# A graph network's gathered edges in 262 equal spans of nodes, with the passes written out

**Trace summary.** The page is one execution under the profiler, slowest core; times in us unless marked ns, Lnnn a source line. Parts: engine busy times, 40 slices in busy tenths (PEclk is TensorE's granted clock), DMA queues, the critical chain, the costliest instruction groups (busy, mean ns, idle before and its releaser), DMA issues.

```text
span 1651.1 us, 33669 instructions
## 1 busy us (share of the span) xinstructions
PE 1445.3 (88%) x7514; PEld 1017.0 (62%) x7514; DVE 1373.4 (83%) x4576; ACT 1193.8 (72%) x2905; POOL 986.4 (60%) x1014
## 2 busy tenths in 40 slices
PE   6400999999999977999999998999999999996775
PEld 3200677777777766788888875555555555555564
DVE  7838698888888857888888883999999999987787
ACT  6874355555555545788888885898888888876877
POOL 5000776766777727777777755766666666625443
PEclk9755999999999987999999999999999999998998
DMA  8799899999999956999999987999976666648998
GB/s 305 297 310 380 262 352 349 342 314 288 283 285 281 286 192 203 337 375 363 343 297 302 297 283 254 291 287 297 291 224 180 181 181 178 180 144 300 410 399 327
DMA packets 226452, 472.59 MB, mean 286 GB/s; under 512 B 37304, under 2 KB 39026, under 8 KB 226368
## 3 DMA queue, kind: packets, MB, share of 16 engines
q1 hardware_dynamic: 197680, 412.79, 70.3%
q0 software_dynamic: 28688, 58.89, 14.6%
HBM read 283.30 MB, written 188.24 MB: 286 GB/s over the span
## 4 chain that ended last, share of the span: by engine, by line
PE 58%; POOL 16%; DMA 9%; issue 7%; DVE 6%; ACT 4%; SPq 0%; ACTq 0%; DVEq 0%; POOLq 0%
POOL gath L904 15%; PE bank L1657 10%; PE bank L1649 10%; PE bank L1764 5%; PE bank L1751 5%; PE bank L1639 5%; PE bank L1757 5%; PE bank L1753 5%; PE bank L1756 5%; DMA XP<-room 4%; ACT room L1135 3%; PE bank L1749 2%; DMA out_y<-room 2%; DVE gath L1516 1%; DVE oh_hi L1186 1%
## 5 line engine op out<-in xcount | busy, mean ns | idle before, releaser
L904 POOL DMA_INDIRECT gath<-XP,ROWI x294 | 301.2, 1024 | 185.6 <-DMA XP<-room 67.4
L904 POOL DMA_INDIRECT gath<-MT,ROWI x294 | 305.4, 1039 | 172.7 <-issue 88.6
L904 POOL DMA_INDIRECT gath<-G,ROWI x294 | 279.9, 952 | 115.9 <-issue 88.1
L1005 ACT ACTIVATE room<-bank,b_sb 128x512 f32<-128x512 f32 x196 | 124.0, 684 | 156.6 <-PE bank L1649 156.6
L1657 PEld LDWEIGHTS bank<-w_sb,room 128*128 128x128 f32 x1568 | 190.3, 192 | 46.4 <-issue 46.4
L1657 PE MATMUL bank<-w_sb,room 128*128 128x128 f32 x1568 | 190.7, 275 | 0.0
L1649 PE MATMUL bank<-room,w_sb 128*128 128x512 f32 x392 | 184.2, 592 | 0.0
L1688 PE MATMUL bank<-gath,onehot 128*128 128x128 f32 x980 | 139.7, 292 | 21.5 <-DMA gath<-G,ROWI 19.6
L1034 ACT ACTIVATE room<-room,st_m,st_r 128x128 f32<-128x128 f32 x384 | 157.0, 481 | 0.0
L1013 ACT ACTIVATE room<-bank,DINV 128x128 f32<-128x128 f32 x392 | 111.8, 368 | 58.2 <-PE bank L1657 58.2
L1780 PE MATMUL bank<-ident,room 128*128 128x128 f32 x784 | 110.7, 293 | 47.6 <-ACT room L1135 42.4
(11 more groups left out here) (230 smaller groups left out, 3247.1 us busy)
## 6 DMA issues: line engine op xcount, KB each, us to landing
MT<-room SPq DMA_DIRECT2D x98, 260.0 KB, 3.8
XP<-room SPq DMA_DIRECT2D x49, 512.0 KB, 5.1
room<-in_xT SPq DMA_DIRECT2D x98, 256.0 KB, 3.3
room<-DQ SPq DMA_DIRECT2D x98, 256.0 KB, 4.8
G<-room SPq DMA_DIRECT2D x98, 256.0 KB, 5.0
OWN<-room SPq DMA_DIRECT2D x98, 256.0 KB
room<-OWN SPq DMA_DIRECT2D x98, 256.0 KB
YT<-room SPq DMA_DIRECT2D x98, 256.0 KB, 4.0
```

Of the source, the lines that this page charges most:

```text
L904: nc.gpsimd.indirect_dma_start(gath[k][:, w, 0:width], None, rows, bass.IndirectOffsetOnAxis(ap=ROWI[:, at:at + 1], axis=0)).then_inc(land ...
L1005: last = nc.scalar.activation(rows[k], bank[2 + 2 * k + h][:], ACT.Relu, bias=b1_sb[:, h:h + 1])
```

**Starting point.**

- time, median of 3 runs: 1654.95 us (1650.62 to 1656.64)
- span of the profiled execution: 1651.1 us
- TensorE busy: 1445.3 us, 88%
- VectorE busy: 1373.4 us, 83%
- ScalarE busy: 1193.8 us, 72%
- GpSimd busy: 986.4 us, 60%
- GpSimd, gathers of the three passes: 301.2, 279.9 and 305.4 us, 294 each
- DMA moved: 472.59 MB, mean 286 GB/s

**Computes.**

```python
def gcn_conv(x, W, b, src, dst):
    h = x @ W
    deg = segment_sum(ones(E), dst) + 1.0
    dinv = rsqrt(deg)
    agg = segment_sum(h[src] * (dinv[src] * dinv[dst])[:, None], dst)
    return agg + h * (dinv * dinv)[:, None] + b

y = x + gcn_conv(relu(gcn_conv(x, W1, b1)), W2, b2)      # 128 -> 256 -> 128
x = layernorm(y)

xs, xd = x[src], x[dst]
att = sigmoid(xs @ W_att[:d] + xd @ W_att[d:] + b_att)
aggregated = segment_sum((xs @ W_msg + b_msg) * att, dst)
gi = aggregated @ W_ih.T + b_ih
gh = x @ W_hh.T + b_hh
r = sigmoid(i_r + h_r); z = sigmoid(i_z + h_z); n = tanh(i_n + r * h_n)
h_new = (1 - z) * n + z * x
out = layernorm(x + gamma * (h_new - mean0(h_new)) * rsqrt(var0(h_new) + eps) + beta)
```

**Change tried.** The spans are no longer cut by group. All nodes are covered by 262 spans of 192 nodes, each with one gather of up to 128 edges. 192 does not divide 512, so every third group (the second of three) meets four spans, the first and the last by 64 nodes each, and the other two meet three; a span across two groups is gathered once and used in both. The 16 places for gathered rows are a ring with one place and one semaphore for each span. The tables of spans are made for 3 x 88 spans in place of 3 x 98. On TensorE, VectorE and ScalarE the three passes are written out as straight code for all 98 groups, with constant addresses and waits. The core of the diff (the same edit of a pass on other engines is left out):

```diff
-FAST_COLS = ((0, 128), (128, 192), (320, 192))
-W = len(FAST_COLS)
-WT = W * NG
+SPAN = 192
+W = 3
+WINDOWS = -(-NP // SPAN)
+NW = -(-WINDOWS // W)
+WT = W * NW
+RING = 4 * J
 WIDE = 2 * P
-BACK = max(at % P for at, n in FAST_COLS)
+BACK = 64
 LATE = NG - 4
 GATES_OF_SLOT = [len(range(first, LATE + 2, 4)) for first in (4, 2)]
 GATES = sum(GATES_OF_SLOT)
@@ -72,28 +75,66 @@
 BF16 = mybir.dt.bfloat16
 
 
-class Mode:
-
-
-    def __init__(self, cols, wide, spans, parts, landings):
-
-        self.cols = cols
-        self.wide, self.spans, self.parts = wide, spans, parts
-        self.landings = landings
-
-    def gathered(self, n, g):
-
-        per_group = 16 * self.landings
-        return g.dma(4, self.landings) + per_group * n * groups_of_slot(g.slot(4), 4)
-
-
-def tiles_of(at, n):
-    return range(at // P, -(-(at + n) // P))
-
-
-SLOW = Mode([(P * j, P) for j in range(J)], P, [(0, P)] * J, [[(j, 0)] for j in range(J)], 1)
-FAST = Mode(FAST_COLS, WIDE, [(at - P * tiles_of(at, n)[0], P * len(tiles_of(at, n))) for at, n in FAST_COLS],
-            [[(w, P * (j - tiles_of(at, n)[0])) for w, (at, n) in enumerate(FAST_COLS) if j in tiles_of(at, n)] for j in range(J)], W)
+class Piece:
+
+
+    def __init__(self, slot, sub, column, origin, at, n, room):
+
+        self.slot, self.sub, self.column = slot, sub, column
+        self.origin, self.at, self.n = origin, at, n
+        self.tiles = range(at // P, -(-(at + n) // P))
+        self.room, self.wide = room, P * len(self.tiles)
+        self.shift = P * self.tiles[0] - origin
+
+    def room_of_tile(self, j):
+        return self.room + P * (j - self.tiles[0])
+
+
+class Slow:
+
+
+    def pieces(self, g):
+        return [Piece(g.slot(4), j, g.index + j * NG, P * j, P * j, P, P * j) for j in range(J)]
+
+    def wait_rows(self, eng, landed, n, g):
+
+        wait(eng, landed[g.slot(4)], g.dma(4) + 16 * n * groups_of_slot(g.slot(4), 4))
+
+
+class Fast:
+
+
+    def pieces(self, g):
+
+        out = []
+        for v in windows_of(g.index):
+            origin = SPAN * v - GN * g.index
+            at, end = max(origin, 0), min(origin + SPAN, GN)
+            room = out[-1].room + out[-1].wide if out else 0
+            out.append(Piece(v % RING // J, v % J, v, origin, at, end - at, room))
+        return out
+
+    def wait_rows(self, eng, landed, n, g):
+
+        for v in windows_of(g.index):
+            if g.index == 0 or v not in windows_of(g.index - 1):
+                eng.wait_ge(landed[v % RING], 16 * (n * windows_of_slot(v % RING) + v // RING + 1))
+
+
+def windows_of(index):
+    return range(GN * index // SPAN, -(-GN * (index + 1) // SPAN))
+
+
+def last_group_of(v):
+
+    return min(SPAN * (v + 1) - 1, NP - 1) // GN
+
+
+def windows_of_slot(u):
+    return len(range(u, WINDOWS, RING))
+
+
+SLOW, FAST = Slow(), Fast()
...
+def run_flat(step, lag, unroll=U):
+
+    def at(t):
+        def group_of(stage_lag):
+            g = Group(t // unroll, t % unroll - stage_lag, None, unroll)
+            return g if 0 <= g.index < NG else None
+        return group_of
+
+    for t in range(NG + lag):
+        step(at(t))
...
-        landed = sems("landed", 4)
+        landed = sems("landed", 4) + list(shared.values())
...
             def gathers(n, rows, sums, sums_by_row, width, used_rows, stored):
 
                 flag = pool.value_load(slow_i[0:1, 0:1], min_val=0, max_val=1)
                 with pool.If(flag < 1):
                     stored()
-                    for index in range(NG):
-                        g = Group(index // U, index % U)
-                        k = g.slot(4)
-                        wait(pool, used_rows, g.freed(4))
-                        for w in range(W):
-                            at = w * NG + index
-                            nc.gpsimd.indirect_dma_start(gath[k][:, w, 0:width], None, rows,
-                                                         bass.IndirectOffsetOnAxis(ap=ROWI[:, at:at + 1], axis=0)).then_inc(landed[k], 16)
-                    for u in range(4):
-                        pool.wait_ge(landed[u], 16 * FAST.landings * (n + 1) * groups_of_slot(u, 4))
+                    for v in range(WINDOWS):
+                        if v >= RING and (v == RING or last_group_of(v - RING) > last_group_of(v - RING - 1)):
+                            pool.wait_ge(used_rows, last_group_of(v - RING) + 1)
+                        nc.gpsimd.indirect_dma_start(gath[v % RING // J][:, v % J, 0:width], None, rows,
+                                                     bass.IndirectOffsetOnAxis(ap=ROWI[:, v:v + 1], axis=0)).then_inc(landed[v % RING], 16)
+                    for u in range(RING):
+                        pool.wait_ge(landed[u], 16 * (n + 1) * windows_of_slot(u))
...
-                    wait(act, landed[k], mode.gathered(2, g))
+                    mode.wait_rows(act, landed, 2, g)
                     wait(act, c_oh, g.freed(2))
-                    for w, (at, n) in enumerate(mode.cols):
-                        last = nc.scalar.activation(c_sg[g.slot(2)][:, at:at + n], c_ad[k][:, at:at + n], ACT.Sigmoid,
-                                                    bias=gath[k][:, w, D:D + 1])
+                    for piece in mode.pieces(g):
+                        cols = slice(piece.at, piece.at + piece.n)
+                        last = nc.scalar.activation(c_sg[g.slot(2)][:, cols], c_ad[k][:, cols], ACT.Sigmoid,
+                                                    bias=gath[piece.slot][:, piece.sub, D:D + 1])
                     last.then_inc(c_sgs, 1)
                 if (g := group_of(2)) and g.gate_early():
...
 
-            def column(table, g, w):
-                return table[:, bass.ds(g.index + w * NG, 1)]
+            def column(table, piece):
+                return table[:, bass.ds(piece.column, 1)]
+
+            def places(piece):
+
+                return iota_b[:, BACK + piece.at - piece.origin:BACK + piece.at - piece.origin + piece.n]
 
             def conv(group_of, mode):
                 if g := group_of(2):
@@ -1344,9 +1399,9 @@
                     nc.vector.tensor_tensor(a_T[k], bank[k][:], a_t[k], ALU.add).then_inc(a_trc, 1)
                 if g := group_of(0):
                     wait(dve, a_agg, g.freed(2))
-                    for w, (at, n) in enumerate(mode.cols):
-                        last = nc.vector.tensor_scalar(onehot[g.slot(2)][:, at:at + n], iota_b[:, BACK:BACK + n],
-                                                       column(LOC, g, w), column(WD, g, w), ALU.is_equal, ALU.mult)
+                    for piece in mode.pieces(g):
+                        last = nc.vector.tensor_scalar(onehot[g.slot(2)][:, piece.at:piece.at + piece.n], places(piece),
+                                                       column(LOC, piece), column(WD, piece), ALU.is_equal, ALU.mult)
                     last.then_inc(a_oh, 1)
...
-                    for w, (shift, n) in enumerate(mode.spans):
-                        last = nc.vector.tensor_scalar(onehot[g.slot(2)][:, w * mode.wide:w * mode.wide + n],
-                                                       iota_b[:, BACK - shift:BACK - shift + n],
-                                                       column(LOC, g, w), column(WD, g, w), ALU.is_equal, ALU.mult)
+                    for piece in mode.pieces(g):
+                        last = nc.vector.tensor_scalar(onehot[g.slot(2)][:, piece.room:piece.room + piece.wide],
+                                                       iota_b[:, BACK + piece.shift:BACK + piece.shift + piece.wide],
+                                                       column(LOC, piece), column(WD, piece), ALU.is_equal, ALU.mult)
...
-                    wait(pe, landed[g.slot(4)], mode.gathered(1, g))
-                    for j, parts in enumerate(mode.parts):
-                        for i, (w, at) in enumerate(parts):
-                            first = w * mode.wide + at
+                    mode.wait_rows(pe, landed, 1, g)
+                    for j in range(J):
+                        parts = [piece for piece in mode.pieces(g) if j in piece.tiles]
+                        for i, piece in enumerate(parts):
+                            first = piece.room_of_tile(j)
                             last = nc.tensor.matmul(bank[k][:, j * D:(j + 1) * D], onehot[k][:, first:first + P],
-                                                    gath[g.slot(4)][:, w, 0:D], start=(i == 0), stop=(i == len(parts) - 1))
+                                                    gath[piece.slot][:, piece.sub, 0:D], start=(i == 0), stop=(i == len(parts) - 1))
...
-                run_pass(dve, lambda group_of: conv(group_of, FAST), 5)
+                run_flat(lambda group_of: conv(group_of, FAST), 5)
                 conv_stored()
-                run_pass(dve, lambda group_of: norm(group_of, FAST), 8, unroll=8)
+                run_flat(lambda group_of: norm(group_of, FAST), 8, unroll=8)
                 norm_stored()
```

(77 more changed lines are left out.)

**Predicted.** The prediction took TensorE as the limit in all three passes. Its terms, +6 + 8 - 8 + 6, were summed to about +10 us, giving 1665 us, range 1640 to 1682; slower by over 0.5% had chance 0.50.

**Outcome.** The edit cost 0.97% of the run time.

| | before | after |
|---|---|---|
| median of 4 runs | 1655.80 us | 1669.84 us |
| range | 1650.62 to 1657.47 | 1668.29 to 1672.17 |
| ratio | | 1.0097, 95% interval 1.0080 to 1.0113 |
| span of the profiled execution | 1651.1 us | 1668.2 us |

The kernel is 14.0 us slower; the quotient of the two medians is 1.0085, inside the interval of the ratio. On ScalarE only the third pass is written out; on VectorE and TensorE all three are.

The account below looks back on a forecast made before the run.

Parts of the forecast that it names:

- TensorE bounds all three passes: All three passes: TensorE is the limit, busy all or nearly all of each stretch; GpSimd comes next, only in the second.
- The price of a narrow product: First and third pass, TensorE: four narrow records per four-piece group cost 0.047 us each beyond their columns, 6 us per pass.
- The second pass comes out even: Second pass: 8 us added by sixth products on TensorE, 8 us saved by shorter waits for gathered rows.
- The added products: Second pass, TensorE: a sixth product of 128 columns in 33 groups adds 8 to 9 us, entered as +8.
- The shorter waits for gathered rows: Start of second pass, TensorE: of 19.3 us waits, 9.2 us first fill stays; about 8 us comes back.
- GpSimd as the strongest way to a faster kernel: Second pass goes at GpSimd's pace: half of 41 us returns, narrow pieces hide, 1638 us; faster by over 0.5% had 0.19.
- Straight code: Written-out passes: removed loop ends and constant addresses bring nothing; slow-side risk of starving an engine of instructions, no size given.

**Why the prediction was right, and which term was too small.**

**The main cause.** The kernel became 14.0 us slower, 1669.84 against 1655.80 us, because the 33 groups that now meet four spans give TensorE two products of only 64 columns each in the first and third pass, and these cost 0.22 us per group more than their columns: they are shorter than the weight load of the record behind them. In the second pass a loss of 7.1 us by added products and a gain of 7.4 us by fewer gathers cancelled. With TensorE given three products of 128, 192 and 192 columns in those groups (the fourth piece is left out, so the sums of these groups are not complete), and all else of the change kept, the kernel took 1653.69 us beside 1653.23 us of the kernel before. With the 64-column products put alone into all 98 groups of the kernel before, it took 1693.66 us, 40.4 us more.

**TensorE bounds all three passes.** Right past the starts of the passes, where the groups followed each other at the pace of its products: 4.37 us in the first pass before, 4.60 us for a four-piece group after. In the second pass before the change this was close: from its first gather to its last, GpSimd took 368.2 us, the pass 368.8 us.

**The price of a narrow product.** The mechanism was right, the size too small. The prediction let records with few columns follow each other at 0.101 us, charged 0.047 us for each of four narrow records, 0.19 us per four-piece group, and so 6 us per pass. Measured are 4.60 - 4.37, or 0.22 us per group: 7.3 us over 33 groups, where the passes grew by 5.6 and 7.2 us. The 0.101 us was a mean over eight 2-column records, of which the first started 0.028 us before the second and all others 0.112 us apart; the weight loads of a four-piece group start 0.112 us apart as well. A 64-column record is through in 0.056 us, so each costs 0.112 - 0.056 = 0.056 us more than its columns, four of them 0.22 us. Of this 0.17 us show within the eight records and 0.05 us in the first wide record behind the last narrow one. The second pass has the same price: there a sixth product of 128 added columns cost 0.22 us, as much as the cut of 128 columns into two halves, which adds none. A product of up to 128 columns so cost two weight loads, whatever its width. The Trainium skill ("TensorE: Matmul & The Clock Gate", section "LDWEIGHTS (loading the stationary operand)") gives a load as columns / 1.2 ns, an estimate of 107 ns for 128 columns; the trace is near it, with 112 ns between loads.

**The second pass comes out even.** Right, and by the two terms named, but one of them met its size partly by luck. The added products were charged at 8 us and cost 7.1 us in the trace: with them left out the pass took 361.4 in place of 368.5 us. The shorter waits for gathered rows were put at 8 us and gave 7.4 us: 368.8 us before, 361.4 us with 32 fewer gathers and the same products on TensorE. But the waits for gathered rows that the profile puts down between 560 and 700 us, 19.3 us before, were still 18.1 us in that kernel, and a wait of 1.8 us for VectorE's matrix of places was gone. Of the 6.3 us that the first sixteen groups gained, 3.4 us are idle time of TensorE and 2.9 us the same records at a clock that stood at 1.2 GHz for 15.1 in place of 21.7 us, which the prediction did not have. The effect itself is steady: these sixteen groups took 60.2 to 61.5 us in the three kernels with 294 gathers and 55.2 to 56.3 us in the three with 262, of which two have the sixth product. Together the pass went from 368.8 to 368.6 us.

**GpSimd as the strongest way to a faster kernel.** It did not happen, though the chain of waits spoke for it: before, 71.5% of the chain from 690 to 980 us were GpSimd's gathers, after none. But TensorE takes 3.74 us per group there (by turns 3.30 and 4.16 us), and GpSimd took three gathers of 1.257 us, 3.77 us. The 1.29 us and 3.88 us of the prediction are too long: it divided all 300 us of its stretch by 232 gathers, but the last of them started at 979.2 us, 11 us before the end of the stretch. With GpSimd out of the way only that small difference and the start of the pass came back; most of the rest became its own waiting for TensorE, 41.3 us where it had been 0.9 us.

**Straight code.** Right, no effect: with the passes written out alone the kernel took 1652.68 us against 1653.23 us, ratio 0.9995 (0.9979 to 1.0011), though its instruction queues moved 1.67 in place of 0.91 MB.

**The sum.** The terms, +6 and +6 for the narrow products of the first and third pass, +8 for the added products of the second and -8 for its shorter waits, make 12 us; the prediction wrote "about +10" and forecast 1665 us, 2 us under its own terms. With 0.22 in place of 0.19 us for a four-piece group they make 14 to 15 us. With the measured lengths of the passes it is 5.6 - 0.2 + 7.2 = 12.6 us of the 14.0 us. The profiled execution shows 17.1 us, of which 3.0 us lie between the second and third pass (31.9 in place of 28.9 us from the last group's gathered products to the first group's); the profiles with three products and with straight code alone have 29.3 and 28.7 us there. So this piece is not a steady cost of the spans or of the straight code. The granted clock in it was 0.83 after and 0.99 before, but also 0.82 with straight code alone, so the clock alone does not explain it, and where it came from in that execution stays open.

**What to carry to other kernels.**

Before a piece is cut so that it crosses tiles or groups, count the products it makes on the engine that bounds the stage, and price a product that is narrower than its weight load by the load and not by its columns. A saving on the second-longest engine is worth only its distance to the longest: compare both per group (3.74 us against 3.77 us here) before believing the chain, because a chain that runs through one engine for 70% of a stage says who arrives last and not by how much. When a change saves in one pass and costs in others, leaving the added products out of each pass in turn separates the terms with few runs.

**What the runs showed of the hardware that was not expected.**

- At full clock float32 records of 2, 64 and 128 columns cost TensorE nearly the same, 0.109 to 0.112 us each, the distance of their weight loads, while 192 columns took 0.162 us: here 64 columns were no cheaper than 128. The first narrow record behind a wide one starts the next at once (0.028 us at 2 columns, 0.056 us at 64), so a mean over a short row of them comes out too low.
- The cost of a narrow float32 product reaches past it: the two 512-column products behind a 64-column one took 1.77 in place of 1.72 us to hand over, in the changed kernel and in the kernel before with its 128-column product cut in two halves alike.
- Busy time did not show it. TensorE's share of busy time in the first pass was 270.0 of 270 us at 4.37 and at 4.60 us per group. The Trainium skill ("Perfetto Trace Analysis", section "Identifying the Most-Contended Engine") warns that matmul busy time is no measure of the distance to the peak because matmuls are pipelined; the trace agrees, and here the distance between group starts was the measure.
- Straight code for 98 groups, on TensorE and VectorE in all passes and on ScalarE in the third, cost nothing that could be measured (0.9995), though the DMA engines had a share of 0.94 and 0.95 in the first two passes.
